# First attention: repeated key and value rows by DMA through a DRAM scratch in place of 0/1 products on TensorE

**Profiler page.** One profiled execution on the slowest core, in us unless ns is written; L12 is line 12 of the kernel. 1 busy time (PEld: TensorE's weight loads), 2 busy tenths in 40 slices (PEclk: granted clock), 3 DMA queues, 4 the chain that ended last, 5 costly groups with the idle time before them and its releaser, 6 DMA issues. The chain is left out here.

```text
span 2333.1 us, 59094 instructions
## 1 busy us (share of the span) xinstructions
PE 1965.2 (84%) x22242; PEld 1593.3 (68%) x22242; DVE 1267.6 (54%) x3165; ACT 764.6 (33%) x1998; POOL 916.5 (39%) x1325
## 2 busy tenths in 40 slices
PE   5699999999533699999976999999999953968992
PEld 4588888888422588888865888888888841435661
DVE  6367777777567222222213666666666656443444
ACT  0134443443110122222213444444444421114551
POOL 5123333333100477777743222222222210763444
PEclk9679999999755799999987999999999986978996
DMA  8200000000304566766733333333333340223335
GB/s 182 66 19 23 23 26 26 26 22 22 92 0 149 184 198 181 199 195 185 198 73 75 92 90 89 90 93 92 93 93 90 88 136 17 75 69 88 98 98 233
DMA packets 139629, 226.85 MB, mean 97 GB/s; under 512 B 20366, under 2 KB 110844, under 8 KB 132669
## 3 DMA queue, kind: packets, MB, share of 16 engines
q1 hardware_dynamic: 102846, 123.56, 18.6%
q0 software_dynamic: 35136, 100.92, 15.8%
q10 hardware_dynamic: 1536, 0.89, 0.1%
HBM read 169.99 MB, written 64.25 MB: 100 GB/s over the span
## 5 line engine op out<-in xcount | busy, mean ns | idle before, releaser
L960 ACT ACTIVATE a_ex<-a_p_s,a_ntop 128x164 f32<-128x164 f32 (+1 forms) x512 | 168.2, 395 | 285.7 <-DVE a_ntop L881 251.8
L881 DVE TENSOR_REDUCE a_ntop<-a_p_s 128x3 f32<-128x492 f32 x192 | 116.2, 605 | 209.4 <-PE a_p_s L1034 209.3
L1964 ACT ACTIVATE s_hid<-s_p_h,s_w 128x256 f32<-128x256 f32 x288 | 112.8, 474 | 299.6 <-PE s_p_h L1994 299.5
L349 DVE TENSOR_TENSOR a_outer<-a_p_e,a_v0x 128x984 f32<-128x984 f32 x128 | 151.3, 1182 | 99.1 <-ACT a_v0x L433 62.9
L2005 PE MATMUL s_p_y<-s_w,s_hid 128*128 128x192 f32 x1152 | 201.5, 328 | 0.0
L2005 PEld LDWEIGHTS s_p_y<-s_w,s_hid 128*128 128x128 f32 x1152 | 185.4, 190 | 8.3 <-issue 8.0
L1024 PE MATMUL a_p_s<-a_qk,a_qh_a 128*32 128x164 f32 x2688 | 180.8, 307 | 0.0
L808 POOL TENSOR_TENSOR a_hbias<-a_hres,a_bo 84x384 f32<-84x384 f32 x32 | 32.1, 1003 | 378.2 <-DMA a_hres<-h 378.2
L1024 PE MATMUL a_p_s<-a_qk,a_qh_b 128*32 128x164 f32 x1344 | 179.4, 306 | 0.0
L1921 DVE COPY s_xt<-s_p_x 128x512 f32<-128x512 f32 x48 | 33.2, 691 | 254.4 <-PE s_p_x L1975 254.4
L1008 PE MATMUL a_p_t<-a_ident,a_ex 128*84 128x128 f32 (+1 forms) x1024 | 146.6, 276 | 28.0 <-ACT a_ex_t L950 21.3
(11 more groups left out here) (341 smaller groups left out, 4429.3 us busy)
## 6 DMA issues: line engine op xcount, KB each, us to landing
a_q_rep<-a_q_rows SPq DMA_DIRECT2D x96, 336.0 KB
slots<-in_a_pad SPq DMA_DIRECT2D x32, 272.8 KB, 3.2
s_x<-slots SPq DMA_DIRECT2D x45, 194.0 KB, 2.5
a_hb<-h SPq DMA_DIRECT2D x128, 63.0 KB
a_hres<-h SPq DMA_DIRECT2D x128, 63.0 KB
s_back<-picked SPq DMA_DIRECT2D x12, 576.0 KB, 8.1
f_h<-h SPq DMA_DIRECT2D x8, 768.0 KB, 8.7
rows<-f_rows SPq DMA_DIRECT2D x1, 4100.0 KB
```

Source lines behind the costliest of these rows:

```text
L349: nc.vector.tensor_tensor(outer[r % 2][:], p_e[:, :, 0:2 * T].rearrange("p m (a t) -> p m a t", a=2), v0x[r % 2][:].unsqueeze(2).broadcast ...
L881: nc.vector.tensor_reduce(ntop[0:rows, QG * k:QG * k + n], p_s[0:rows, k % 2, 0:n * T].rearrange("p (i t) -> p i t", i=n), AX, ALU.max, ne ...
L960: a = nc.scalar.activation(ex[k % 3][0:rows, sl, :], p_s[0:rows, k % 2, sl * T:(sl + 1) * T], ACT.Exp, bias=ntop[0:rows, at:at + 1])
L1964: nc.scalar.activation(hidden(ch, k)[:], sums(ch, k), ACT.Gelu_apprx_tanh, bias=w[s][:, B1 + k:B1 + k + 1]).then_inc(gelu_done, 1)
```

**Starting point.**

| what | value |
|---|---|
| time, median of 3 runs | 2336.99 us (2324.16 to 2342.16) |
| profiled execution: time, and span of the profile | 2334.94 us, 2333.1 us |
| busy over the whole span | PE 1965.2 us (84%), DVE 1267.6 (54%), ACT 764.6 (33%), POOL 916.5 (39%) |
| first attention in the span | `outer` written from 88.7 to 596.7 us |
| `heads_out` (L499), whole | 2304 matmuls |
| `v0x` copies (L433), whole | 128, 569 ns each |
| a DMA like the new ones, in the second attention | `a_q_rep<-a_q_rows`, 96 issues, 336.0 KB each |

**Computes.**

```python
q, k, v0 = jnp.split(x @ Wqkv.T, 3, axis=-1)          # each B, 12 heads, 164 tokens, 16
v = jnp.einsum('bhti,bhtj,eij->bhte', k, v0, Wv3) + bv
k_cum = jnp.cumsum(k, axis=2)
v_cum = jnp.cumsum(v, axis=2)
K, V = _get_slice(k_cum, l_idx, r_idx), _get_slice(v_cum, l_idx, r_idx)
logits = jnp.einsum('bhtd,bhsd->bhts', q, K) * scale
...
out = jnp.einsum('bhts,bhsd->bhtd', att[..., :-1], V) + att[..., -1:] * V_tail
```

**Patch.** The 0/1 matrices, `heads_out` and the copies `spread_v` are gone. SyncE stores the key and value rows of a batch to a DRAM scratch (four DMAs), waits for them, and reads them back in six DMAs, repeated over 128 partitions by an access pattern with a step of zero, into `kv_rep`: for each group of six heads two blocks of key rows and one of value rows, 128 partitions x 984 floats each. `kv_rep`, like `qkv`, has two buffers. `products` reads both factors from SBUF. The projection (`turn_in`, `copy_xt`, `project_in`, `copy_qkv`) is moved to two batches ahead, the parts of ACT, DVE and POOL are put in another order, and four PSUM tiles get banks of their own, so some waits for reuse go.

```diff
-        v0x = [sb(f"v0x{i}", [128, NM, T]) for i in range(2)]
+        kv_rep = [sb(f"kv_rep{p}", [128, 3, G, HG, T]) for p in range(2)]
+        kv_rows = [[nc.dram_tensor(f"a0_{n}_rows{p}", (HS, G * HG * T), F32, kind="Internal").ap() for n in "kv"]
+                   for p in range(2)]
...
+            def repeat_rows(b, p):
+
+                sp.wait_ge(qkv_copied, 2 * b + 2)
+                for g in range(G):
+                    for n in range(2):
+                        sp.dma_start(kv_rows[p][n].rearrange("i (g h t) -> g h i t", g=G, h=HG)[g],
+                                     qkv[p][:, 2 + 2 * n + g, :]).then_inc(kv_stored, 16)
+                sp.wait_ge(kv_stored, 64 * b + 64)
+                for g in range(G):
+                    of_group = slice(g * HG * T, (g + 1) * HG * T)
+                    for a in range(3):
+                        if a < 2:
+                            rows = kv_rows[p][0][8 * a:8 * a + 8, of_group].unsqueeze(1).broadcast_to([8, HS, HG * T])
+                        else:
+                            rows = kv_rows[p][1][:, of_group].unsqueeze(0).broadcast_to([8, HS, HG * T])
+                        sp.dma_start(kv_rep[p][:, a, g, :, :].rearrange("p h t -> p (h t)"), rows
+                                     ).then_inc(kv_rep_in[p][g], 16)
...
-            staged(sp, main, {0: [(load, 2), (residual, -2), (store, -2)]})
+            staged(sp, main, {0: [(load, 2), (residual, -2), (repeat_rows, 1), (store, -2)]})
...
-            def products(b, r):
-                dve.wait_ge(v0_copied, NRD * b + r + 1)
+            def products(b, p, r):
+                g, odd = ROUNDS[r]
+                if odd == 0:
+                    dve.wait_ge(kv_rep_in[p][g], 24 * b + 48 - 24 * p)
                 wait_reuse(dve, bilin_done, NRD * b + r - 1)
-                nc.vector.tensor_tensor(outer[r % 2][:], p_e[:, :, 0:2 * T].rearrange("p m (a t) -> p m a t", a=2),
-                                        v0x[r % 2][:].unsqueeze(2).broadcast_to([128, NM, 2, T]), ALU.mult
+                nc.vector.tensor_tensor(outer[r % 2][:],
+                                        kv_rep[p][:, 0:2, g, odd::2, :].rearrange("p a m t -> p m a t"),
+                                        kv_rep[p][:, 2, g, odd::2, :].unsqueeze(2).broadcast_to([128, NM, 2, T]), ALU.mult
                                         ).then_inc(outer_ready, 1)
...
             def copy_qkv(i):
                 def part(b, p):
                     act.wait_ge(qkv_done, 2 * b + i + 1)
+                    if i == 0:
+                        wait_reuse(act, logits_done, b - 1)
+                    else:
+                        wait_reuse(act, outer_ready, NRD * (b - 1))
...
-            def spread_v(b, r):
-                act.wait_ge(spread_done, NRD * b + r + 1)
-                wait_reuse(act, outer_ready, NRD * b + r - 1)
-                nc.scalar.copy(v0x[r % 2][:], p_e[:, :, 2 * T:3 * T]).then_inc(v0_copied, 1)
...
             staged(act, main, {
-                (0, 1): [(copy_vt, -1)],
-                (1, 1): [(copy_qkv(0), 1), (exponentials, 0)],
-                (2, 1): [(normalise, 2), (copy_qkv(1), 1), (copy_turned, -1)],
-                (3, 1): [(copy_xt, 2)]})
+                0: [(copy_vt, -1)],
+                1: [(normalise, 2), (exponentials, 0)],
+                2: [(copy_turned, -1), (copy_xt, 2)],
+                3: [(copy_qkv(0), 2), (copy_qkv(1), 2)]})
...
-            def heads_out(b, p, r):
-
-                g, odd = ROUNDS[r]
-                wait_reuse(pe, outer_ready, NRD * b + r)
-                for a in range(3):
-                    for m in range(NM):
-                        rows = slice(32 * m, 32 * m + 32)
-                        src = qkv[p][rows, 2 + g, :] if a < 2 else qkv[p][rows, 4 + g, :]
-                        mm = nc.tensor.matmul(p_e[:, m, a * T:(a + 1) * T], spread[rows, 2 * m + odd, a, :], src,
-                                              start=True, stop=True, tile_position=(32 * m, 0))
-                mm.then_inc(spread_done, 1)
...
             def main(b, p, place):
                 pe.wait_ge(qkv_copied, 2 * b + 2)
                 for r in range(NRD):
-                    heads_out(b, p, r)
                     if r > 0:
                         contract(b, r - 1)
                     place(r)
 
             staged(pe, main, {
                 0: [(last_round, -1), (context, -2), (logits, 0)],
-                1: [(project_in(0), 1)],
-                2: [(project_in(1), 1), (turn, -1)],
-                3: [(project_out, -2), (turn_in, 2)]})
+                2: [(turn, -1), (turn_in, 2)],
+                3: [(project_out, -2), (project_in(0), 2), (project_in(1), 2)]})
```

More of the change, by code:

```diff
@@ L107, in attention0_consts @@
     wproj = sb("wproj", [GF, G, D])
-    spread = sb("spread", [GF, HG, 3, 128])
     wv_pad = sb("wv_pad", [128, 2, 3 * HS])
@@ L115, in attention0_consts @@
     consts = [(ident[:], c["ident"]), (wqkv[:], c["wqkv"]), (wproj[:], c["wproj"]),
-              (spread[:], c["spread"]), (bv[:], c["bv"]), (reset[:], c["reset"]),
+              (bv[:], c["bv"]), (reset[:], c["reset"]),
               (head_mask[:], c["head_mask"]), (tail_rows[:], c["tail_rows"]), (set_mask[:], c["set_mask"]),
               (wv_pad[:, :, HS:2 * HS], c["wv"])]
-    return consts, {"ident": ident, "wqkv": wqkv, "wproj": wproj, "spread": spread, "wv_pad": wv_pad, "bv": bv, "reset": reset, "head_mask": head_mask, "tail_rows": tail_rows, "set_mask": set_mask}
+    return consts, {"ident": ident, "wqkv": wqkv, "wproj": wproj, "wv_pad": wv_pad, "bv": bv, "reset": reset, "head_mask": head_mask, "tail_rows": tail_rows, "set_mask": set_mask}
 @stage
@@ L141, in build_attention0 @@
         NRD = len(ROUNDS)
-        ident, wqkv, wproj, spread, wv_pad, bv, reset, head_mask, tail_rows, set_mask = (k[n] for n in (
-            "ident", "wqkv", "wproj", "spread", "wv_pad", "bv", "reset", "head_mask", "tail_rows", "set_mask"))
+        ident, wqkv, wproj, wv_pad, bv, reset, head_mask, tail_rows, set_mask = (k[n] for n in (
+            "ident", "wqkv", "wproj", "wv_pad", "bv", "reset", "head_mask", "tail_rows", "set_mask"))
         half = sb("half", [TR, 2])
@@ L183, in build_attention0 @@
         p_x = ps("p_x", [128, 512])
+        p_d = ps("p_d", [128, 512])
         p_q = ps("p_q", [128, 2, 512])
-        p_e = ps("p_e", [128, NM, 512])
         p_v = ps("p_v", [128, 512])
         p_a = ps("p_a", [128, 512])
+        p_m = ps("p_m", [128, 2, 512])
         p_xt = p_x[0:GF, 0:G * T].rearrange("p (g t) -> p g t", g=G)
-        p_vd = p_x[0:NG, 0:G * GF].rearrange("p (g f) -> p g f", g=G)
+        p_vd = p_d[0:NG, 0:G * GF].rearrange("p (g f) -> p g f", g=G)
         p_vt = p_v[0:GF, 0:G * T].rearrange("p (g t) -> p g t", g=G)
@@ L192, in build_attention0 @@
         p_o = p_a[0:TR, 0:2 * D].rearrange("p (j f) -> p j f", j=2)
-        p_c = p_q[0:GF, 0, 0:G * T].rearrange("p (g t) -> p g t", g=G)
-        p_w = p_q[0:GF, 1, 0:G * T].rearrange("p (g t) -> p g t", g=G)
+        p_c = p_m[0:GF, 0, 0:G * T].rearrange("p (g t) -> p g t", g=G)
+        p_w = p_m[0:GF, 1, 0:G * T].rearrange("p (g t) -> p g t", g=G)
         cleared = sem("cleared")
@@ L209, in build_attention0 @@
         qkv_copied = sem("qkv_copied")
-        spread_done = sem("spread_done")
-        v0_copied = sem("v0_copied")
+        kv_stored = sem("kv_stored")
+        kv_rep_in = [[sem(f"kv_rep_in{p}_{g}") for g in range(G)] for p in range(2)]
         outer_ready = sem("outer_ready")
@@ L314, in main @@
                 place(0)
-            staged(pool, main, {0: [(v_sums, -1), (root, 2), (k_sums, 1)]})
+            staged(pool, main, {0: [(root, 2), (v_sums, -1), (k_sums, 1)]})
         @block.vector
@@ L396, in main @@
                     place((r, 0))
-                    products(b, r)
+                    products(b, p, r)
                     place((r, 1))
             staged(dve, main, {
-                (0, 1): [(context, -2), (scan_v, -1), (scale_logits, 0)],
-                (1, 1): [(shift_logits, 0), (statistics, 2)],
+                (0, 1): [(context, -2), (statistics, 2), (scan_v, -1), (scale_logits, 0)],
+                (1, 1): [(shift_logits, 0)],
                 (2, 1): [(sum_weights, 0), (scan_k, 1)],
@@ L452, in main @@
                 for r in range(NRD):
-                    place((r, 0))
-                    spread_v(b, r)
-                    place((r, 1))
+                    place(r)
             staged(act, main, {
-                (0, 1): [(copy_vt, -1)],
-                (1, 1): [(copy_qkv(0), 1), (exponentials, 0)],
-                (2, 1): [(normalise, 2), (copy_qkv(1), 1), (copy_turned, -1)],
-                (3, 1): [(copy_xt, 2)]})
+                0: [(copy_vt, -1)],
+                1: [(normalise, 2), (exponentials, 0)],
+                2: [(copy_turned, -1), (copy_xt, 2)],
+                3: [(copy_qkv(0), 2), (copy_qkv(1), 2)]})
         @block.tensor
@@ L469, in turn_in @@
```

(5 more changed lines are left out.)

**Outcome.** The kernel now needs 16.7% more time.

The changed kernel takes 2718.06 us (median of 10 runs, 2704.39 to 2736.09), the kernel before beside it 2327.83 us: a ratio of 1.167, 95% interval 1.163 to 1.171. That is 390 us slower, where 180 us had been forecast, and outside the range. In the profiled executions 363 us of it lie between the first and the last product of the first attention, the rest ahead of and behind them.

The account below looks back on a forecast made before the run. The prediction took DMA to bound the first attention: six repeated reads of 17 to 21 us plus 3.2 us for the store, likeliest 21 us per batch, 5.6 us more, times 32: 180 us slower, 2515 us, range 2410 to 2620 us.

Parts of the forecast that it names:

- the forecast's sum for a batch: First attention: repeated reads plus the store and its wait, 20 to 24 us per batch, likeliest 21, 5.6 us more than before.
- DMA will bound a batch, TensorE and VectorE will wait: First attention after the change: a batch of 20 to 24 us is set by DMA transfers, and both engines wait.
- The other side that it named: More reads in flight use the idle DMA half: batch about 13 us, near 2260 us; chance of over 1% faster 0.13.
- The six blocks take 17 us, at 180 GB/s, to 21 us: First attention's repeated reads, 3.02 MB per batch, timed by the second attention's three DMAs of the same form, 1.03 MB.
- The store's turn adds 3.2 us, a batch takes 20 to 24 us, likeliest 21: Scratch store and its wait precede the reads on one queue; next batch's stores queue behind, so two buffers don't hide it.
- TensorE is left with 11 us and VectorE with 12: First attention without added reads: TensorE loses 4.4 us of 15.4, VectorE needs 11.9; batch about 12, stage some 110 us shorter.

**Why the prediction was right in its direction and wrong in its size.**

The main cause of the slowdown is the repeated reads: they use only half of the DMA engines. With the very same bytes read in an order whose outermost step is 16 long and no longer 8, and nothing else changed but the order of the weights, the kernel takes 2489 us in place of 2718: 229 of the 390 us. The train of reads falls from 22.6 to 13.1 us per batch, while the DMA share rises from a flat half to 9 tenths and more. The traces don't name the engines, but they show the pieces under way: while a train flows, 8 or 9 at once nearly all the time with the step of 8, mostly 16 or 17 with the step of 16.

The step that failed is the forecast's sum for a batch. It put the reads at 17 to 21 us and the store's turn at 3.2 us, and took 21 us as likeliest, 5.6 us more than before. The reads took 22.6 us and the pause to the next train 5.3 us, 27.9 us together; by the time from the first product to the last a batch grew by 11.4 us, from 16.0 to 27.4.

- "DMA will bound a batch, TensorE and VectorE will wait": right. TensorE is busy 32.6 of 60 us, where it had been busy 60, and the 28 us of a batch follow the reads and what queues behind them. The prediction saw from the second attention's like DMAs that half of the engines' time stays unused, and that carried over. The other side that it named, more reads in flight filling the idle half, did not come: six reads in flight stayed at half as well; only the shape of the access pattern changed it. The Trainium skill, page "DMA: Bandwidth & Descriptors", section "Rules for kernel authors", says that an outermost dimension of a size below 16, such as a leading zero-stride broadcast, confines the whole DMA to at most that many engines. Here the confining step was the leading one of size 8, zero-stride for the value rows and over real rows for the key rows, and the traces agree: half share at 8, nearly full at 16.
- "The six blocks take 17 us, at 180 GB/s, to 21 us": this term was too small. They take 22.6 us, 3.02 MB at 134 GB/s. The 180 GB/s came from the last ten slices of one short train, in which a piece of 2688 bytes took 121 ns on average; the whole of that train, scaled by bytes, gave 21. Over all 96 DMAs of that form in the kernel before such a piece takes 160 ns, which for eight at once is 134 GB/s, just the rate that the new reads got (237 ns for 3936 bytes). So the form was the right model, and the sample was its fast end: at 180 GB/s the reads come out 5.8 us too short.
- "The store's turn adds 3.2 us, a batch takes 20 to 24 us, likeliest 21": 5.3 us pass between two trains, 2.1 us more. The four stores wait behind the running reads, and so does the load of the next rows (VectorE waits 166.1 us for it in 22 batches). The prediction also took a likeliest case near the lower end of its own terms: 21 + 3.2 would have been 24. With the stores issued from ScalarE's queue the kernel gained only 19 us, but there too they ran behind the reads, and the reads waited for them; so how the pause divides between stores and load was not shown. The load was left in SyncE's queue, and moving it wasn't tried.
- "TensorE is left with 11 us and VectorE with 12, so with nothing added a batch would take about 12 us and the stage lose 110 us": this step was far off too, though the forecast didn't rest on it. With the reads cut to a sixteenth of their bytes the kernel still takes 2480 us (one run), 19.9 us per batch. Busy times were summed where a chain across engines counts. Two parts of it were separated. Putting the parts of the work back at their old places (with the reads from a constant) gave 105 us: 2375 us. In the new order the statistics, GpSimd's root, the turn and both projections of one batch lie in a row, and TensorE has next to no other work in between; it stood idle there and its granted clock fell to 0.50. Then, taking one factor of VectorE's product from PSUM gave 75 us more: 2300 us, 1% below the kernel before.
- What that last run shows was in no row that the prediction used: while VectorE multiplies two operands in SBUF, GpSimd stands still. With that factor moved (and one PSUM bank shared again to make room), operations of GpSimd that had taken 1.04 and 1.65 us beside a product took 0.19 and 0.23 us. The old products read PSUM, so moving the factors to SBUF held GpSimd up, which no sum of busy times shows. The Trainium skill, page "SBUF — State Buffer", section "SBUF: two separate sides", states that a VectorE instruction with two SBUF inputs and a GpSimd instruction that reads SBUF exclude each other for a whole instruction at one pair of ports. The rows agree: the delayed operations end within 0.1 us of the product.

These steps do not simply add up to the 390 us. With the reads on half of the engines the chain is hidden behind them; it shows only once they are faster. What is shown is the order of the limits, per batch, by the time from the first product to the last: 27.4 us with the reads on half of the engines, 20 us by the chain in the new order, 17 us in the old order, 14.6 us without GpSimd's standstill (the last two with a sixteenth of the bytes). What TensorE's lowered clock costs of it was not separated, and a kernel with full reads on all engines, the old order and a PSUM factor was not tried.

**What to carry to other kernels.**

Before moving work from an engine to DMA, compute the bytes per batch at the mean rate of a DMA of the same access pattern over all its uses in the trace (134 GB/s here) and not in its best stretch (180 GB/s), and look whether the share stops at a fraction: a leading step of 8 kept half of the engines idle, and turning the two steps round was worth 229 us. Count what queues behind those transfers, small loads as well as stores; issuing the stores from another queue did not bring them past the reads here. And a stage from which the bounding engine's work is taken isn't as short as the next engine's busy time: look at which work had filled the waits of the chain, and whether operands that move from PSUM to SBUF stop GpSimd.

**What the runs showed of the hardware that was not expected.**

- GpSimd operations of 0.19 to 0.23 us took 1.04 to 1.65 us beside VectorE's 1.17 us products of two SBUF operands (2.17 us where a scan of two SBUF operands came just before), and none did beside a product with one operand in PSUM; the product itself took 1.16 us there too. In the kernel before, too, a GpSimd operation of 0.37 us took up to 0.83 us beside VectorE's division, which reads two operands in SBUF.
- Stores issued from ScalarE's queue while SyncE's train of reads was under way started 85% of their pieces only after the train had ended.
- With 16 in place of 8 as the outermost step the pieces of 3936 bytes took 267 ns in place of 237 on average, so the train became 1.7 times as fast (22.6 to 13.1 us), not twice.
- TensorE's granted clock, 1.00 from 180 to 600 us of the kernel before, was 0.64 on average in the window at 300 us of the kernel after, where TensorE waits about half the time.
